# First rotation of a pairwise-product network read in place, with the start of the kernel reordered

## The chip, the cores and the metric

One Trainium2 chip, all 8 cores. Each core computes its own eighth of the batch, and no core waits for another. The metric is the device time in microseconds of the slowest core. The engines are TensorE (PE), VectorE (DVE), ScalarE (ACT), GpSimd (POOL) and SyncE (SP); POOL and SP do nothing here but issue transfers.

## What is computed

The input has 2048 rows of 40 fields of 8 numbers. A batch norm comes first, then a squeeze-and-excite gate, then all pairs of fields, once gated and once not, through three dense layers:

```python
x = (emb - bn_mean) * rsqrt(bn_var + BN_EPS) * bn_weight + bn_bias
V0 = x.reshape(B, 40, 8)
Z = V0.mean(axis=-1)
A = relu(relu(Z @ se_w1.T) @ se_w2.T)
Vse = V0 * A[:, :, None]
# bilinear(V) = (V @ w_bl.T)[:, I] * V[:, J] for the 780 pairs I < J
h = concatenate([bilinear(Vse), bilinear(V0)], axis=1).reshape(B, -1)   # 12480 columns
h = relu(h @ d_w1.T + d_b1)      # 1024
h = relu(h @ d_w2.T + d_b2)      # 512
return sigmoid(h @ d_w3.T + d_b3)
```

## The kernel before

A core holds its 256 batch rows as columns, and fields times embedding on the partitions. A *group* is 8 fields, 64 partitions, and there are five groups. A block of `v_tab` (the normalized x) is a pair of groups, `BLOCKS = [(0, 1), (2, 3), (4, 4), (1, 3), (3, 2)]`; `t_tab` holds x times w_bl for the first three blocks (`NATURAL`). Phase 0 works on the tables as they are, phase 1 on the gated ones.

The first dense layer is by far the most work: its 12480 input columns are cut into 98 tiles of 128. For every tile n, DVE makes the product of a left side (rows of t) and a right side (rows of v) in `praw` (`product(n)`, L470), ACT rounds it to `phi` (L387), and DVE takes the rest in `plo` (L482). The tile's 128x1024 weights `w` are loaded by POOL into a ring of six (L370), rounded by ACT into `whi` (L379), and DVE takes the rest in `wlo` (L474). TensorE then adds whi x phi (L652), wlo x phi (L655) and whi x plo (L658) into four banks, 12 matmuls of 512 columns for each tile. The rings of `whi`, `wlo` and `praw` have four buffers each, so ACT and DVE can be about three tiles ahead.

Which fields meet is set by the tile. A *cross* tile `("cross", ph, c, j, blk)` meets the groups of `LEFT[j]` with those of `BLOCKS[blk]`, the left side turned by c fields; there are five for every rotation c of 0 to 7. A *within* tile meets a group with itself turned. As DVE reads both sides from the same partitions, a left side that is turned, or that pairs groups as no block does, has to be copied by DMA: `left` is a ring of four rotations, filled by `load_left` (L293) from `t_tab`, or from rotation 2 on from `t_twice`, a doubled copy of `t_tab` (`load_twice`, L271). Rotation 1 (`SPLIT_ROTATION`) comes straight from `t_tab` in split pieces, eight transfers. `within` is filled by `load_within` (L303), eight transfers for a tile. In rotation 0 only j = 0 is read from `t_tab` in place; j = 1 and 2 are copied.

The order of the tiles is: rotation 0 (tiles 0 to 4), rotation 1 (5 to 9), within tile 10, rotation 2 (11 to 15), within tile 16, and so on. SP issues all copies in one written-out order, each behind its waits. DVE runs, from tile 2 on, `product(n + 1)`, `split_w(n)` (wlo), `split_feature(n)` (plo). ACT runs `round_w(n)`, `round_feature(n)`.

The start, in the order of the data: x arrives in two parts (blocks 0 and 1, then 2 to 4; L320, L321), is centred and scaled (`centre`, L513, and `normalize`, L517 on DVE or L398 on ACT), `project(blk)` on TensorE (L693) makes t, ACT copies it out of its bank into `t_tab` (`copy_t`, L391, which counts `t_ready`). `squeeze(blk)` (L602) starts the gate's small layers, `excite` (L609) ends them behind tile 8. Ten matmuls on zeros (L698) run first. The last three tiles are worked for the first half of the batch, then for the second, and L648 is in the last tile. The two small layers follow.

Of the kernel before, what the change touches and what calls it, by code (L numbers as in the profile page):

```python
# [16 lines left out]
P = 128  # L17
# [16 lines left out]
LEFT = [(0, 1), (0, 2), (3, 2)]  # L34
# [5 lines left out]
CROSS = [(0, 1), (0, 2), (0, 4), (1, 3), (2, 2)]  # L40

# [49 lines left out]
BN_ORDER = [0, 1, 2, 4, 3]  # L91

# [3 lines left out]
def build():  # L96
# [39 lines left out]
    left = sb("left", [P, LEFT_RING, len(LEFT), NB])  # L136
# [79 lines left out]
    rotations = sorted(crosses)  # L216

    def left_dmas(ph, c):
        return 3 if c == 0 else 8 if (ph, c) == SPLIT_ROTATION else 4
# [4 lines left out]
    def left_slot(ph, c):  # L224
        return rotations.index((ph, c)) % LEFT_RING

    def left_count(ph, c):
        at = rotations.index((ph, c))
        return 16 * sum(left_dmas(*r) for r in rotations[at % LEFT_RING:at + 1:LEFT_RING])
# [11 lines left out]
    def operands(n):  # L241
        tile, rows = TILES[n], rows_of(n)
        if tile[0] == "cross":
            _, ph, c, j, blk = tile
            if c == 0 and j == 0:

                t = t_tab[:, ph, 0, :] if n else bank[:, SMALL, 0:NB]
# [9 lines left out]
    with ctx, nc.Block() as block:  # L257

        @block.sync
        def _(sp):  # L260
# [13 lines left out]
            def load_left(ph, c):  # L274
                slot, signal = left_slot(ph, c), left_in[left_slot(ph, c)]
                at = rotations.index((ph, c))
                if at >= LEFT_RING:

                    sp.wait_ge(products, crosses[rotations[at - LEFT_RING]][-1] + 1)
# [40 lines left out]
            sp.dma_start(v_tab[:, 0, 0:2, :], x_rows[:, 0:2, :]).then_inc(x_in[0], 16)  # L320
# [3 lines left out]
            sp.wait_ge(t_ready, 2)  # L324
            load_left(0, 0)
# [3 lines left out]
            sp.wait_ge(twice_in[0], 64)  # L329
# [3 lines left out]
            sp.wait_ge(v_ready[2], 1)  # L333
            for n, tile in enumerate(TILES):
                if tile[0] != "cross":
                    load_within(n)
                elif crosses[tile[1], tile[2]][0] == n and (tile[1], tile[2]) > SPLIT_ROTATION:
                    _, ph, c, _, _ = tile
                    if (ph, c) == (1, 0):
                        sp.wait_ge(twice_in[1], 64)  # L340
                    load_left(ph, c)
# [31 lines left out]
        def _(act):  # L373
# [27 lines left out]

            act.wait_ge(warm_set, 1)
# [3 lines left out]
            round_w(0)  # L406
            normalize(2)
# [3 lines left out]
            copy_t(1)  # L411
# [36 lines left out]
        def _(dve):  # L448
            def product(n):
                tile, rows = TILES[n], rows_of(n)  # L450
                if tile[0] == "cross":
                    _, ph, c, j, blk = tile
                    if c == 0 and j == 0:
                        if n == 0:
                            dve.wait_ge(t_psum, 1)
                        elif ph == 0:
                            dve.wait_ge(t_ready, 1)
# [8 lines left out]
                if n >= P_RING:  # L466

                    dve.wait_ge(p_lo, n - P_RING + 1)
                a, b = operands(n)
# [59 lines left out]
            dve.wait_ge(x_in[0], 16)  # L529
            centre(0)  # L530
            dve.wait_ge(bn_step, 3)
            nc.vector.scalar_tensor_tensor(corr, sq, -0.5, inv, ALU.mult, ALU.mult).then_inc(bn_step, 1)
            centre(1)
# [275 lines left out]
```

## Time and profile before

| | |
|---|---|
| timed runs, median of 3 | 316.93 us (316.44 to 317.05) |
| profiled execution, slowest core (3), span | 338.8 us |
| profiled execution, the other die's cores, span | 306.8 to 313.4 us |
| core 5 (slowest of that die), span | 313.4 us |
| page, core 3: PE busy / DVE / ACT / POOL | 315.7 / 207.0 / 148.1 / 52.0 us |
| moved by DMA | 67.62 MB |

The profiled execution has no time of its own besides the spans of its cores: a span runs from a core's first to its last instruction, and the timed runs include what lies around it. The two dies differ in this execution, so the views below are of core 5 where not said otherwise. The profile gives for each instruction its start and length, and for idle time of an engine what released it ("<-DVE wlo"). "x2" behind a row is the number of instructions merged in it. The clock of TensorE is given as a share of full speed.

### The profile page before, as it was taken

Reading aid. Unit: us, or ns where it says so; the run is one execution under the profiler, and the core shown is the slowest. Engines: PE = TensorE matmul, PEld = TensorE weight load, DVE = VectorE, ACT = ScalarE, POOL = GpSimd, SP = SyncE. Lnnn points to the kernel's source line nnn. Section 1 sums busy time; section 2 is a strip of 40 time slices with the busy share of each in tenths; the row PEclk is TensorE's granted clock in tenths of the full one; section 3 lists DMA queues with packets and bytes.
Section 4 is the critical chain, followed back from the end, with each engine's and each line's share of the span. In section 5 each row is a group of like instructions: output and inputs, shape, how many; then the busy total and the mean of one; then the engine's idle time right before and its main releaser. Section 6 shows DMA issues by size and latency. Waiting matters only on the chain.

```text
span 338.8 us, 5161 instructions; the slowest of 8 cores (306.8 to 338.8 us)
## 1 busy us (share of the span) xinstructions
PE 315.7 (93%) x1285; PEld 256.3 (76%) x1285; DVE 207.0 (61%) x351; ACT 148.1 (44%) x224; POOL 52.0 (15%) x102
## 2 busy tenths in 40 slices
PE   5987959999999999999999999999999999999960
PEld 2565838888888888888887888888888888888850
DVE  4648359655655655665665565577789966662430
ACT  1746434344344344344344434444576655540200
POOL 2112102111111111111111111111111221000000
PEclk9797978888888888888888888899999999999995
DMA  6599839998998996754858684766965655300000
GB/s 164 150 286 277 301 97 294 311 248 251 287 280 268 301 292 220 266 169 172 266 177 266 219 269 144 235 199 200 263 201 188 209 198 189 126 0 0 2 1 0
DMA packets 31438, 67.62 MB, mean 200 GB/s; under 512 B 5293, under 2 KB 17202, under 8 KB 31410
## 3 DMA queue, kind: packets, MB, share of 16 engines
q0 software_dynamic: 14112, 51.39, 47.1%
q1 hardware_dynamic: 17298, 15.90, 18.6%
q8 instruction: 12, 0.20, 0.2%
q14 instruction: 16, 0.13, 0.2%
HBM read 55.34 MB, written 0.00 MB: 163 GB/s over the span
## 4 chain that ended last, share of the span: by engine, by line
PE 82%; DMA 7%; SPq 5%; issue 1%; DVE 1%; ACT 0%; DVEq 0%; ACTq 0%
PE bank L655 26%; PE bank L658 26%; PE bank L652 26%; DMA t_twice<-t_tab 3%; SPq L293 3%; DMA v_tab<-x_rows 2%; DMA within<-v_tab 2%; SPq L303 2%; PE bank L686 1%; PE bank L688 1%; PE bank L687 1%; SPq L271 1%; PE bank L677 1%; PE bank L641 0%; PE bank L639 0%
## 5 line engine op out<-in xcount | busy, mean ns | idle before, releaser
L474 DVE TENSOR_TENSOR wlo<-wraw,whi 128x1024 fp32r<-128x1024 f32 x98 | 119.9, 1224 | 85.4 <-ACT whi L379 85.4
L379 ACT ACTIVATE whi<-wraw 128x1024 fp32r<-128x1024 f32 x98 | 103.9, 1060 | 141.2 <-PE bank L658 129.0
L655 PE MATMUL bank<-wlo,phi 128*128 128x512 f32 x380 | 126.8, 417 | 7.6 <-DVE wlo L474 7.6
L652 PE MATMUL bank<-whi,phi 128*128 128x512 f32 x380 | 126.7, 417 | 0.0
L658 PE MATMUL bank<-whi,plo 128*128 128x512 f32 x380 | 126.4, 416 | 0.0
L655 PEld LDWEIGHTS bank<-wlo,phi 128*128 128x128 f32 x380 | 78.4, 207 | 24.8 <-issue 8.8
L652 PEld LDWEIGHTS bank<-whi,phi 128*128 128x128 f32 x380 | 78.0, 206 | 16.9 <-issue 0.8
L658 PEld LDWEIGHTS bank<-whi,plo 128*128 128x128 f32 x380 | 78.3, 206 | 16.4
L370 POOL DMA_DIRECT2D wraw<-w x98 | 51.8, 529 | 237.9 <-DVE wlo L474 236.6
L387 ACT ACTIVATE phi<-praw 128x256 fp32r<-128x256 f32 x97 | 38.9, 401 | 12.7 <-DVE praw L470 12.7
L482 DVE TENSOR_TENSOR plo<-praw,phi 128x256 fp32r<-128x256 f32 x97 | 40.5, 418 | 0.0
L470 DVE TENSOR_TENSOR praw<-left,v_tab 128x256 f32<-128x256 f32 x74 | 30.9, 418 | 7.1 <-DMA left<-t_tab 7.0
L470 DVE TENSOR_TENSOR praw<-within 128x256 f32<-128x256 f32 (+1 forms) x18 | 7.5, 418 | 9.0 <-DMA within<-v_tab 9.0
L686 PE MATMUL bank<-w2hi,h1hi 128*128 128x256 f32 (+1 forms) x24 | 7.8, 324 | 0.0
L441 ACT ACTIVATE h1hi<-bank 128x512 fp32r<-128x512 f32 x4 | 2.2, 596 | 12.6 <-PE bank L677 12.6
L687 PE MATMUL bank<-w2lo,h1hi 128*128 128x256 f32 (+1 forms) x24 | 7.7, 319 | 0.0
L688 PE MATMUL bank<-w2hi,h1lo 128*128 128x256 f32 (+1 forms) x24 | 7.6, 318 | 0.0
L580 DVE SCALAR_TENSOR_TENSOR h1lo<-bank,h1hi 128x512 fp32r<-128x512 f32 x4 | 2.6, 686 | 5.7 <-ACT h1hi L441 5.7
L698 PE MATMUL bank<-idle 128*128 128x512 bf16 x10 | 4.0, 580 | 1.9 <-DVE idle L506 1.9
L569 DVE TENSOR_TENSOR w2lo<-w2raw,w2hi 128x512 fp32r<-128x512 f32 x8 | 5.5, 684 | 0.0
L686 PEld LDWEIGHTS bank<-w2hi,h1hi 128*128 128x128 f32 x24 | 4.6, 190 | 0.5 <-issue 0.2
L436 ACT ACTIVATE w2hi<-w2raw 128x512 fp32r<-128x512 f32 x8 | 4.9, 616 | 0.0
(67 smaller groups left out, 67.3 us busy)
## 6 DMA issues: line engine op xcount, KB each, us to landing
wraw<-w POOLq DMA_DIRECT2D x98, 512.0 KB, 5.5
left<-t_twice SPq DMA_DIRECT2D x26, 128.0 KB, 5.0
w2raw<-w SPq DMA_DIRECT2D x8, 256.0 KB, 6.9
left<-t_twice SPq DMA_DIRECT2D x26, 64.0 KB, 5.0
t_twice<-t_tab SPq DMA_DIRECT2D x8, 128.0 KB, 6.5
within<-t_tab SPq DMA_DIRECT2D x10, 56.0 KB
within<-v_tab SPq DMA_DIRECT2D x10, 56.0 KB
b1s<-b SPq DMA_DIRECT2D x1, 512.0 KB, 6.1
```

The costliest lines, as they stand in the source:

```text
L370: pool.dma_start(wraw[:, n % W_RAW, :], w1[n]).then_inc(w_in[n % W_RAW], 16)
L379: nc.scalar.activation(whi[:, n % W_RING, :], wraw[:, n % W_RAW, :], ACT.Copy).then_inc(w_hi, 1)
L387: nc.scalar.activation(phi[0:rows, n % P_RING, :], praw[0:rows, n % P_RING, :], ACT.Copy).then_inc(p_hi, 1)
L470: nc.vector.tensor_tensor(praw[0:rows, n % P_RING, :], a, b, ALU.mult).then_inc(products, 1)
L474: nc.vector.tensor_tensor(wlo[:, n % W_RING, :], wraw[:, n % W_RAW, :], whi[:, n % W_RING, :].bitcast(f32), ALU.subtract).then_inc(w_lo, 1)
L482: nc.vector.tensor_tensor(dst, praw[0:rows, slot, :], phi[0:rows, slot, :].bitcast(f32), ALU.subtract).then_inc(p_lo, 1)
L652: nc.tensor.matmul(h1_bank(bt, h), whole, w[0][h], start=False, stop=False)
L655: nc.tensor.matmul(h1_bank(bt, h), whole, w[1][h], start=False, stop=False)
L658: last = nc.tensor.matmul(h1_bank(bt, h), lo, w[0][h], start=False, stop=False)
L686: nc.tensor.matmul(dst, hi, w2hi[:, k, cols], start=k == 0, stop=False)
L687: nc.tensor.matmul(dst, hi, w2lo[:, k, cols], start=False, stop=False)
L688: last = nc.tensor.matmul(dst, lo, w2hi[:, k, cols], start=False, stop=k == KT2 - 1)
```

## The change

Rotation 0 (in both phases) uses another list of tiles, `CROSS_IN_PLACE`, all of whose left sides can be read in place: t_tab block 0 for two of them, block 1 for two, and for the fifth (left groups 0 and 2, right groups 1 and 3) the product is made in two halves of 64 partitions, both read from partitions 0 to 63 of the tables and written to the two halves of `praw`. `left` then serves rotations 1 to 7 only. Beside that the start is written in another order: x's first part is issued by ACT, the loads of w of tiles 1 and 2 wait for the two parts of x, `copy_t(1)` comes before `copy_t(0)`, rotation 1's copies are issued in two steps behind them, the first within tile's copies come before the wait for `t_twice` and before rotation 2's, squeezes 0 and 1 stand behind tile 0, and DVE runs `split_w(n)`, `split_feature(n)`, `product(n + 1)`.

```diff
-LEFT = [(0, 1), (0, 2), (3, 2)]
+LEFT = [(0, 1), (0, 2), (3, 2), (2, 3)]
+SHIFTED = 3
+CROSS_IN_PLACE = [(0, 1), (0, 2), (0, 4), (1, 3), (3, 2)]
-            tiles += [("cross", ph, c, j, blk) for j, blk in CROSS]
+            tiles += [("cross", ph, c, j, blk) for j, blk in (CROSS if c else CROSS_IN_PLACE)]
+T_ORDER = [1, 0, 2]
...
# operands(n)
+            if n == 0:
+                t = bank[:, SMALL, 0:NB]
+            elif c == 0:
+                t = t_tab[:, ph, 0 if j == 0 else 1, :]
# SP, load_left
-                for h, g, j, n in LEFT_RUNS[1:] if c == 0 else LEFT_RUNS:
-                    if c == 0:
-                        runs = [(0, group_rows(t_tab, ph, g, 0, HALF))]
-                        n, j = (1, 1) if (h, g) == (0, 0) else (n, j)
-                    elif (ph, c) == SPLIT_ROTATION:
+                for h, g, j, n in sorted(LEFT_RUNS, key=lambda run: run[1] < 2):
+                    if (ph, c) == SPLIT_ROTATION:
+                        sp.wait_ge(t_ready, T_ORDER.index(g // 2) + 1)
...
# SP, in order
-            sp.dma_start(v_tab[:, 0, 0:2, :], x_rows[:, 0:2, :]).then_inc(x_in[0], 16)
-            sp.wait_ge(t_ready, 2)
-            load_left(0, 0)
             load_left(0, 1)
             load_twice(0)
-            sp.wait_ge(twice_in[0], 64)
             sp.wait_ge(t_ready, NATURAL)
...
+            load_within(withins[0])
+            sp.wait_ge(twice_in[0], 64)
+            load_left(0, 2)
# POOL
+                if 1 <= n <= 2:
+                    pool.wait_ge(x_in[n - 1], 16)
# ACT
+            act.dma_start(v_tab[:, 0, 0:2, :], x_rows[:, 0:2, :]).then_inc(x_in[0], 16)
...
             round_w(0)
+            copy_t(1)
             normalize(2)
             act.wait_ge(products, 1)
             copy_t(0)
-            copy_t(1)
# DVE, product(n)
+                if tile[0] == "cross" and tile[2] == 0 and tile[3] == 1:
+                    if ph == 0:
+                        dve.wait_ge(v_ready[len(BLOCKS) - 1], 1)
+                    for h in range(2):
+                        last = nc.vector.tensor_tensor(praw[h * HALF:(h + 1) * HALF, n % P_RING, :], t_tab[0:HALF, ph, h, :],
+                                                       v_tab[0:HALF, ph, NATURAL + h, :], ALU.mult)
# DVE, in order
-            dve.wait_ge(scaled, 1)
-            dve.wait_ge(centred, 2)
-            normalize(0)
-            normalize(1)
-            dve.wait_ge(x_in[1], 16)
-            centre(2)
+            for blk in range(2):
+                centre(blk)
+                dve.wait_ge(scaled, 1)
+                dve.wait_ge(centred, blk + 1)
+                normalize(blk)
...
             product(0)
-            centre(4)
             split_feature(0)
+            dve.wait_ge(x_in[1], 16)
+            centre(2)
             split_w(0)
+            centre(4)
             product(1)
+            centre(3)
             for n in range(1, NT):
-                if 1 < n < NT - 1:
-                    product(n + 1)
                 split_w(n)
                 split_feature(n)
-                if n == 1:
-                    centre(3)
-                    product(2)
+                if n < NT - 1:
+                    product(n + 1)
# PE
             project(1)
-            squeeze(0)
-            squeeze(1)
...
                     project(2)
+                    squeeze(0)
+                    squeeze(1)
                     squeeze(2).then_inc(squeeze_psum, 1)
```

On SP the copies of rotation 0 (three), rotation 1 (eight), `t_twice` (four) and the first of the first within tile stand like this before:

```order
L293 DMA left<-t_tab 64x256
L293 DMA left<-t_tab 64x2x256
L293 DMA left<-t_tab 64x256
L293 DMA left<-t_tab 56x256
...
L293 DMA left<-t_tab 8x256
L271 DMA t_twice<-t_tab 64x2x256 x4
L303 DMA within<-t_tab 56x256 [waits twice_in0,t_ready,v_ready0,v_ready1,v_ready2]
```

And in the changed kernel:

```order
L297 DMA left<-t_tab 56x2x256 [waits t_ready]
L297 DMA left<-t_tab 8x2x256
L297 DMA left<-t_tab 56x256 [waits t_ready]
...
L277 DMA t_twice<-t_tab 64x2x256 x4
L307 DMA within<-t_tab 56x256 [waits t_ready,v_ready0,v_ready1,v_ready2]
...
L307 DMA within<-v_tab 8x256
L297 DMA left<-t_twice 64x2x256 [waits twice_in0]
```

Rotation 0's three copies are gone, and the wait for `t_twice` (`twice_in0`) has moved from the first within copy to rotation 2's first copy.

On DVE, the steps of tiles 2 to 5 before, from `product(2)` on:

```order
L470 TENSOR_TENSOR praw<-t_tab,v_tab 128x256 [waits t_ready,v_ready4]
L470 TENSOR_TENSOR praw<-left,v_tab 128x256 [waits left_in0,v_ready3]
L474 TENSOR_TENSOR wlo<-wraw,whi 128x1024 [waits w_hi]
L482 TENSOR_TENSOR plo<-praw,phi 128x256 [waits p_hi]
L470 TENSOR_TENSOR praw<-left,v_tab 128x256 [waits left_in0,v_ready2,p_lo]
L474 TENSOR_TENSOR wlo<-wraw,whi 128x1024 [waits w_hi]
L482 TENSOR_TENSOR plo<-praw,phi 128x256 [waits p_hi]
L470 TENSOR_TENSOR praw<-left,v_tab 128x256 [waits left_in1,v_ready1,p_lo]
```

And in the changed kernel, again from `product(2)`:

```order
L487 TENSOR_TENSOR praw<-t_tab,v_tab 128x256 [waits t_ready,v_ready4]
L491 TENSOR_TENSOR wlo<-wraw,whi 128x1024 [waits w_hi]
L499 TENSOR_TENSOR plo<-praw,phi 128x256 [waits p_hi]
L482 TENSOR_TENSOR praw<-t_tab,v_tab 64x256 [waits t_ready,v_ready3,v_ready4]
L482 TENSOR_TENSOR praw<-t_tab,v_tab 64x256
L491 TENSOR_TENSOR wlo<-wraw,whi 128x1024 [waits w_hi]
L499 TENSOR_TENSOR plo<-praw,phi 128x256 [waits p_hi]
L487 TENSOR_TENSOR praw<-t_tab,v_tab 128x256 [waits t_ready,v_ready2,p_lo]
L491 TENSOR_TENSOR wlo<-wraw,whi 128x1024 [waits w_hi]
L499 TENSOR_TENSOR plo<-praw,phi 128x256 [waits p_hi]
L487 TENSOR_TENSOR praw<-left,v_tab 128x256 [waits left_in0,v_ready1,p_lo]
```

Products 3 and 4 wait for no copy, and every product from 3 on stands behind wlo and plo of the tile before it.

## Rows read from the trace of the kernel before

**Rows 1.** The list of cores: span, mean granted clock of TensorE.

```profile
core 5: 313.4 us, clock 0.973
...
die 0 (median of its cores): 337.2 us, clock 0.886
die 1 (median of its cores): 312.7 us, clock 0.977
```

**Rows 2.** The same stretch of core 3, then of core 5; PEclk stands third from the end.

```profile
50.00:210.00 160.00, 160.00 (x605) 131.65 (x605) 100.63 (x163) 69.87 (x103) 27.97 (x53) 0.81 0.82 248
...
50.00:210.00 160.00, 160.00 (x704) 131.49 (x703) 114.22 (x182) 80.76 (x119) 32.07 (x61) 1.00 0.97 276
```

**Rows 3.** Stretches of core 5: length, busy PE PEld DVE ACT POOL, PEclk, DMA share, GB/s.

```profile
0.00:6.00 6.00, 4.12 (x10) 1.31 (x10) 2.01 (x9) 1.69 (x3) 1.91 (x7) 1.00 0.49 121
6.00:10.00 4.00, 2.38 (x10) 0.99 (x9) 2.36 (x9) 1.40 (x2) 0.00 (x0) 1.00 1.02 328
25.00:35.00 10.00, 9.15 (x33) 7.45 (x34) 9.62 (x17) 7.28 (x13) 2.63 (x5) 0.83 0.95 291
40.00:50.00 10.00, 7.19 (x27) 5.57 (x27) 7.18 (x15) 4.10 (x6) 1.19 (x3) 0.83 0.68 167
```

**Rows 4.** Waits of core 5: us in total, times, longest us.

```profile
ACT whi L379 <- PE bank L658: 107.1, 83, 1.6
...
PE bank L655 <- DVE wlo L474: 5.3, 3, 2.8
```

**Rows 5.** TensorE's rows of core 5; the last two are core 6's.

```profile
9.98 1.17 PE L619 MATMUL bank<-whi,phi 128*128 128x512 f32 x4 [0.46 <-DVE phi L545]
...
13.62 0.59 PE L602 MATMUL bank<-v_tab,head 64*5 64x256 f32 x2
14.14 0.73 PE L652 MATMUL bank<-whi,phi 128*128 128x512 f32 x2
...
25.85 0.70 PE L655 MATMUL bank<-wlo,phi 128*128 128x512 f32 x2 [1.98 <-DVE wlo L474]
...
36.64 0.62 PE L652 MATMUL bank<-whi,phi 128*128 128x512 f32 x2
...
38.00 0.62 PE L652 MATMUL bank<-whi,phi 128*128 128x512 f32 x2
...
L648 PE MATMUL bank<-whi,plo x4: 388/389/393, 282.6 to 288.3; 128*128 128x512 f32 x4
...
15.07 0.73 PE L652 MATMUL bank<-whi,phi 128*128 128x512 f32 x2
...
L648 PE MATMUL bank<-whi,plo x4: 389/393/400, 284.9 to 290.5; 128*128 128x512 f32 x4
```

**Rows 6.** ACT's and DVE's rows of core 5, start and length first.

```profile
8.11 1.06 ACT L379 ACTIVATE whi<-wraw 128x1024 fp32r<-128x1024 f32 x1 [4.43 <-DMA wraw<-w]
...
5.84 0.41 DVE L513 TENSOR_SCALAR v_tab<-v_tab,head 128x256 f32<-128x256 f32 x1 [1.60 <-DMA v_tab<-x_rows]
...
9.42 0.42 DVE L545 TENSOR_TENSOR phi<-bank,v_tab 128x256 fp32r<-128x256 f32 x1
...
24.15 0.42 DVE L470 TENSOR_TENSOR praw<-left,v_tab 128x256 f32<-128x256 f32 x1 [4.00 <-DMA left<-t_tab]
...
42.82 0.43 DVE L470 TENSOR_TENSOR praw<-within 128x256 f32<-128x256 f32 x1 [7.71 <-DMA within<-v_tab]
```

**Rows 7.** SP's issues of core 5: start, length with its waits between them.

```profile
11.06 8.49 SPq L293 DMA_DIRECT2D left<-t_tab  x11
19.59 2.69 SPq L271 DMA_DIRECT2D t_twice<-t_tab  x4
29.86 1.60 SPq L303 DMA_DIRECT2D within<-t_tab  x2
...
36.31 2.62 SPq L293 DMA_DIRECT2D left<-t_twice  x4
```

**Rows 8.** DMA issues of core 5: KB of one, median us to landing.

```profile
wraw<-w POOLq DMA_DIRECT2D x98, 512.0 KB, 6.4
```

More of the change, by code:

```diff
@@ L135, in build @@
     t_twice = sb("t_twice", [P, PHASES, 2, 2, NB])
-    left = sb("left", [P, LEFT_RING, len(LEFT), NB])
+    left = sb("left", [P, LEFT_RING, SHIFTED, NB])
     within = sb("within", [P, WITHIN_RING, 2, NB])
@@ L216, in build @@
     rotations = sorted(crosses)
+    shifted = [r for r in rotations if r[1]]
     def left_dmas(ph, c):
-        return 3 if c == 0 else 8 if (ph, c) == SPLIT_ROTATION else 4
+        return 8 if (ph, c) == SPLIT_ROTATION else 4
     def within_dmas(tile):
@@ L224, in left_slot @@
     def left_slot(ph, c):
-        return rotations.index((ph, c)) % LEFT_RING
+        return shifted.index((ph, c)) % LEFT_RING
     def left_count(ph, c):
-        at = rotations.index((ph, c))
-        return 16 * sum(left_dmas(*r) for r in rotations[at % LEFT_RING:at + 1:LEFT_RING])
+        at = shifted.index((ph, c))
+        return 16 * sum(left_dmas(*r) for r in shifted[at % LEFT_RING:at + 1:LEFT_RING])
     def within_slot(n):
@@ L244, in operands @@
             _, ph, c, j, blk = tile
-            if c == 0 and j == 0:
-                t = t_tab[:, ph, 0, :] if n else bank[:, SMALL, 0:NB]
+            if n == 0:
+                t = bank[:, SMALL, 0:NB]
+            elif c == 0:
+                t = t_tab[:, ph, 0 if j == 0 else 1, :]
             else:
@@ L275, in load_left @@
                 slot, signal = left_slot(ph, c), left_in[left_slot(ph, c)]
[L276 removed]
+                at = shifted.index((ph, c))
                 if at >= LEFT_RING:
[L279 to L285 removed]
+                    sp.wait_ge(products, crosses[shifted[at - LEFT_RING]][-1] + 1)
+                for h, g, j, n in sorted(LEFT_RUNS, key=lambda run: run[1] < 2):
+                    if (ph, c) == SPLIT_ROTATION:
+                        sp.wait_ge(t_ready, T_ORDER.index(g // 2) + 1)
                         runs = [(0, group_rows(t_tab, ph, g, c * EMB, HALF - c * EMB)),
@@ L333, in _ @@
             sp.wait_ge(v_ready[2], 1)
+            load_within(withins[0])
+            sp.wait_ge(twice_in[0], 64)
+            load_left(0, 2)
             for n, tile in enumerate(TILES):
                 if tile[0] != "cross":
-                    load_within(n)
-                elif crosses[tile[1], tile[2]][0] == n and (tile[1], tile[2]) > SPLIT_ROTATION:
+                    if n != withins[0]:
+                        load_within(n)
+                elif crosses[tile[1], tile[2]][0] == n:
                     _, ph, c, _, _ = tile
-                    if (ph, c) == (1, 0):
+                    if (ph, c) == (1, 1):
                         sp.wait_ge(twice_in[1], 64)
-                    load_left(ph, c)
+                    if c and (ph, c) > (0, 2):
+                        load_left(ph, c)
                     at = rotations.index((ph, c))
@@ L452, in product @@
                     _, ph, c, j, blk = tile
[L453 to L457, printed above, removed]
+                    if n == 0:
+                        dve.wait_ge(t_psum, 1)
+                    elif c == 0:
+                        if ph == 0:
+                            dve.wait_ge(t_ready, 2)
                     else:
@@ L468, in product @@
                     dve.wait_ge(p_lo, n - P_RING + 1)
+                if tile[0] == "cross" and tile[2] == 0 and tile[3] == 1:
+                    if ph == 0:
+                        dve.wait_ge(v_ready[len(BLOCKS) - 1], 1)
+                    for h in range(2):
+                        last = nc.vector.tensor_tensor(praw[h * HALF:(h + 1) * HALF, n % P_RING, :], t_tab[0:HALF, ph, h, :],
+                                                       v_tab[0:HALF, ph, NATURAL + h, :], ALU.mult)
+                    last.then_inc(products, 1)
+                    return
                 a, b = operands(n)
```

4 lines of the change are left out of this document (1 added, 3 removed).

## The prediction

> **What bounds the kernel now.** I read the list of cores first [rows 1]. The profiled execution has one die at a mean clock of 0.886 that ended near 337.2 us, and one at 0.977 that ended at 312.7. Between 50 and 210 us core 3 was granted 0.81 and core 5, at the same work, 1.00 [rows 2]. The timed runs have a median of 316.9 us, which fits die 1. So the sum is made on core 5, the slowest of that die: span 313.4 us, and 316.9 - 313.4 = 3.5 us around it, which I hold fixed.
>
> Next the rows of stretches. In those 160 us TensorE of core 5 is busy without a break at full clock, DVE 114 and ACT 81 us of them [rows 2], and the waits show ACT idle 107 us for TensorE [rows 4]. So from 50 us on the end is a fixed train of matmuls. Six of them take 36.64 to 38.00, 1.36 us, 0.2267 each, 2.72 us a tile [rows 5]. From tile 1's first matmul (14.14) to the first of L648 (282.6) there are 1138 starts (93 tiles of 12, one of 8, and 14 of the last three tiles) and three of half length of `excite`, together 1138 x 0.2267 + 3 x 0.113 = 258.3 us. The trace has 282.6 - 14.14 = 268.5. **10.2 us are lost after tile 1**, nearly all before 50 us [rows 5].
>
> Where they go: DVE waits for copies, for the last time 7.71 us before product 10 (42.82), and before that for product 5 until 24.15 and shortly for product 3 [rows 6]. As a product stands ahead of `wlo` of its own tile or the one before, TensorE is idle before L655 three times, 5.3 us together [rows 4]. After the second and third time it runs at half clock (1.2 GHz) for a while: a mean of 0.83 over 25 to 35 and over 40 to 50 us [rows 3], which lacks 0.17 x 10 = 1.7 us each. 5.3 + 3.4 = 8.7; the other 1.5 I put to the restarts, where a matmul's record runs past the next start. I use the 10.2, which needs none of that.
>
> The copies are late because of SP's queue: it starts at 11.06, issues eleven left copies in 8.49 us and four t_twice copies until 22.28, then waits for their landing until 29.86 before it issues anything for the first within tile [rows 7].
>
> **The change, part by part.**
>
> *Rotation 0 in place.* Product 3 becomes two products of 64 partitions. A product of 128 takes 0.42 us [rows 6]; half the partitions may cost half or all of that, so the two add 0 to 0.42 us of DVE, twice in the kernel. I take 0.4, as 256 columns stay 256 columns. It lies in DVE's idle time; with that gone, it would be 0.8. Products 3 and 4 then wait only for t_tab and v_tab. The first stall goes, and so do three issues of 0.77 (8.49 / 11) ahead of rotation 1.
>
> *Rotation 1's copies.* SP may start when t_tab block 1 is copied, which ACT now does right behind whi of tile 0, near 9.4 us (below), not 11.06. Eight issues of 0.77 end at 15.6. Before, the product could start 4.6 us after the last of the eleven was issued (19.55 to 24.15), so now at 20.2. From product to its tile's first L655 it took 1.7 us (24.15 to 25.85) [rows 5, 6], and two matmuls of whi stand before that one, so a product is needed 1.25 us before its tile. Tile 5 stands at 14.2 + 4 x 2.72 = 25.1, the product is needed by 23.8. Margin 3.6 us: the second stall goes.
>
> *First within tile ahead of the t_twice landing.* t_twice is issued from 15.6 to 18.3 (2.69 us for four), the eight within copies until 24.8 (29.86 to 36.31 before, 6.45), and they may be used 6.5 us later as before (36.31 to 42.82): 31.3. Needed: 14.2 + 9 x 2.72 + 0.3 - 1.25 = 37.7. Margin 6.4: the third stall goes. What is late next would be rotation 2's left sides. t_twice was seen landed 7.6 us after its last issue (22.28 to 29.86), so near 25.9; four issues until 28.5 and 4.6 us of way give 33.1, needed near 40. SP's later copies are as much earlier.
>
> *Start.* Before, the first tile began at 9.98, behind phi (9.42), which stood behind centre(2) and x's second part. Now DVE needs only the first part (5.84) and four short steps and has phi ready to start near 7.6. Then the bound is whi of tile 0: its w landed at 8.11, ACT takes 1.06 us, 9.17 [rows 6]. With the loads of tiles 1 and 2 held back, head, x and the first w are 1.27 MB by their shapes. 121 GB/s up to 6 us is 0.73 MB, and the other 0.54 at 328 GB/s end at 7.65 [rows 3]. So the first matmul comes between 8.8 (w earlier) and 9.2 (w as before); I take 9.0, 1.0 us gained. That x's first part is issued by ACT gains nothing by itself here, since w is later.
>
> *Squeezes behind tile 0.* Squeezes 0 and 1 ran ahead of tile 0 in TensorE's idle time. Behind project(2) each costs what squeeze(2) does, 13.62 to 14.14, 0.52 us [rows 5]: +1.04 on the path. Tile 1 comes at 9.0 + (14.14 - 9.98) + 1.04 = 14.2, against 14.14. **The start nets nothing** on core 5. Core 6 began tile 1 at 15.07 and may gain up to 0.8.
>
> *Loads of w held back.* Tile 1's is issued at 5.8. Bounds for its landing: by bytes, 0.52 MB more at 328 GB/s, 9.2; by the median way of a load, 6.4 us [rows 8], 12.2. I take 11, since it has less beside it than the median one. Then whi, v_tab block 4 and phi follow by 13.1, in time for 14.2; at 12.2 phi is at 14.3 and tile 1 loses 0.1, plo some more. Tile 3's load is issued with wlo of tile 0, now near 10.4, lands near 17, and is needed by 19.
>
> *DVE's order.* Product n+1 now stands behind wlo and plo of tile n: a late copy no longer holds up the tile in hand. Past 50 us ACT runs ahead until TensorE frees a buffer [rows 4], so it changes nothing there. Phase 1's first rotation loses three copies that nothing waited for.
>
> **Sum** on core 5: 313.4 - 10.2 (stalls) - 1.0 (first tile) + 1.04 (squeezes) = 303.2; with 3.5 around it 306.7. I forecast **306.8 us**, 3.2% faster. Bounds: another core may set the time, as core 6 loses 284.9 - 15.07 - 258.3 = 11.5 [rows 5] and 0.8 at its start: down to 304.5. Late first loads cost 0.2 to 1.5: up to 308.5.
>
> **Rivals.**
>
> 1. *One stall stays.* Rotation 1's copies still cross the loads of w, which with them fill 0.95 of the DMA engines at 291 GB/s [rows 3]. If they need over 8.2 us from the last issue (4.6 before and a margin of 3.6), or w of tiles 1 and 2 comes 2 us late, TensorE stops once: 1 to 2.8 us idle and 1.7 of half clock, 309.5 to 311.3. For: this margin is the smallest of the three. Against: fewer copies stand ahead of them.
> 2. *The copies only queue earlier.* If bandwidth and not the queue set the landings, issuing sooner lands nothing sooner, and only the first, short stall goes: 314 to 316. Against: a share of 0.68 in 40 to 50 us, where DVE waited for within copies that were issued one by one.
> 3. *Slower.* Without the early pauses die 1 runs as dense from 14 us as from 50 on, and a limit could take it to 0.81 as it took die 0. The price is die 0's median less die 1's, 337.2 - 312.7 = 24.5 us: 306.8 + 24.5 = 331. It decides once about 66 of such 160 us have used up the 10.1 us. For: all of die 0 fell. Against: die 1 ran the same train for 160 us at 1.00 with nothing to pause it [rows 2]. The Trainium skill (TensorE: Matmul & The Clock Gate, Seeing it yourself) says that a die falls to 13/16 of its clock within 5 to 20 us of a third core starting dense matmuls, for as long as they last. Die 0's 0.81 agrees with it, die 1's 1.00 does not; by the rule alone the time would be this rival's.
>
> **How the numbers follow.** Forecast 0.70 (its own range 304.5 to 308.5), rival 1 0.18, rival 2 0.07, rival 3 0.05. The range 304.5 to 311 takes in the forecast and nearly all of rival 1. A measurement tells 0.2% (0.6 us) from no change. Faster: 0.70 + 0.18 + 0.05 of rival 2 = 0.93; same: 0.02; slower: 0.05.
>
> **What would show it.** Right: no wait of DVE for left or within in the first 50 us, no idle time before L655's successor, clock 1.00 from tile 1 on, tile 1 at 14.2, give or take 0.5, the first matmul of L648's successor near 272.5; SP's first left issue near 9.4, its first within issue near 18.3. Wrong: a clock under 1 after 15 us (rival 1), copies issued early that land as late as before (rival 2), 0.81 on a die that had 1.00 (rival 3), or tile 1 past 15.

## The result and the profile after

The changed kernel took **312.84 us** (median of 4 runs, 312.15 to 313.59), against 316.93 (median of 3, 316.44 to 317.05) for the kernel before on the same chip. The ratio is 0.9866 (95% interval 0.9837 to 0.9895): 1.3% faster, where 3.2% and 306.8 us were forecast. The time lies outside the range, on the side of a smaller gain. Executions in which one die ran below the clock of the other, or that took over 1.5% longer than the kernel's fastest, are left out of all times, ranges and ratios here, which on the chip of kernels e to k leaves none of the kernel before, so these are set against the changed one's 312.84.

The list of cores of the changed kernel (span, mean granted clock of TensorE; the execution took 312.15 us) answers to [rows 1]:

```profile
core 0: 310.6 us, clock 0.980
core 1: 303.1 us, clock 0.990
...
core 5: 307.0 us, clock 0.976
...
core 7: 301.9 us, clock 0.985
die 0 (median of its cores): 306.7 us, clock 0.982
die 1 (median of its cores): 305.6 us, clock 0.978
```

The cores do the same work and end 8.7 us apart. Core 5, on which the sum was made, ended at 307.0 where the sum said 303.2, and it isn't the core that sets the time.

The stretches of core 5 (length, busy PE PEld DVE ACT POOL, clock, DMA share, GB/s), for [rows 3] and the second of [rows 2]:

```profile
0.00:6.00 6.00, 4.13 (x10) 1.31 (x10) 1.84 (x8) 1.69 (x3) 1.23 (x6) 1.00 0.60 122
6.00:10.00 4.00, 1.36 (x5) 0.60 (x4) 3.22 (x11) 0.41 (x1) 0.73 (x2) 0.88 0.87 287
10.00:18.00 8.00, 7.10 (x20) 4.59 (x20) 4.15 (x8) 4.72 (x10) 1.59 (x3) 0.64 0.56 178
18.00:50.00 32.00, 32.00 (x143) 26.54 (x143) 26.21 (x47) 19.28 (x30) 7.36 (x14) 1.00 1.03 285
50.00:210.00 160.00, 160.00 (x703) 131.45 (x703) 113.73 (x181) 81.78 (x120) 31.67 (x61) 1.00 0.93 274
```

From 18 to 50 us TensorE has no gap and its clock is 1.00; the mean of 0.83 in two stretches of before and the waits for wlo [rows 4] are gone. From 10 to 18 us the clock is 0.64, where it was 1.00 before.

TensorE's start on core 5, then its first L663 of the last tile, for [rows 5] (start, length; the bracket is the idle time before it):

```profile
7.58 0.67 PE L708 MATMUL bank<-v_tab,diag 128*128 128x256 f32 x2 [1.57 <-DVE v_tab L534]
8.43 0.67 PE L708 MATMUL bank<-v_tab,diag 128*128 128x256 f32 x2 [0.17 <-DVE v_tab L534]
10.90 2.04 PE L634 MATMUL bank<-whi,phi 128*128 128x512 f32 x4 [1.80 <-ACT whi L386]
12.74 1.91 PE L634 MATMUL bank<-whi,plo 128*128 128x512 f32 x4
14.45 1.72 PE L634 MATMUL bank<-wlo,phi 128*128 128x512 f32 x4
16.01 0.59 PE L708 MATMUL bank<-v_tab,diag 128*128 128x256 f32 x2
16.54 1.55 PE L617 MATMUL bank<-v_tab,head 128*5 128x256 f32 x6
18.02 0.73 PE L667 MATMUL bank<-whi,phi 128*128 128x512 f32 x2
...
L663 PE MATMUL bank<-whi,plo x4: 388/389/393, 277.4 to 283.0; 128*128 128x512 f32 x4
```

Here is the loss. Tile 0 starts at 10.90, not at 9.98 as before or 9.0 as forecast, and its twelve matmuls need 5.1 us (10.90 to 16.01), where before they and project(2) together took 3.6 (9.98 to 13.62) [rows 5] and so 3.1 alone (project(2) starts at 13.10). The first four take 2.04 instead of 1.17: that is TensorE at the lower of its two clocks, 1.2 GHz. Tile 1 starts at 18.02, 3.9 us later than before.

ACT's and DVE's first rows on core 5, for [rows 6]:

```profile
9.59 1.06 ACT L386 ACTIVATE whi<-wraw 128x1024 fp32r<-128x1024 f32 x1 [4.14 <-DMA wraw<-w]
```

```profile
4.98 0.17 DVE L537 TENSOR_SCALAR bn_work<-head 128x5 f32<-128x5 f32 x1 [2.53 <-DMA head<-head_rows]
...
6.50 0.41 DVE L530 TENSOR_SCALAR v_tab<-v_tab,head 128x256 f32<-128x256 f32 x1
...
8.45 0.42 DVE L560 TENSOR_TENSOR phi<-bank,v_tab 128x256 fp32r<-128x256 f32 x1 [0.17 <-DVE v_tab L534]
```

The tile's w landed at 9.59 (8.11 before), and `head`, the first thing DVE needs, at 4.98. And SP's issues with the wait at its end, for [rows 7]:

```profile
11.01 7.22 SPq L297 DMA_DIRECT2D left<-t_tab  x8
18.27 2.76 SPq L277 DMA_DIRECT2D t_twice<-t_tab  x4
21.32 1.62 SPq L307 DMA_DIRECT2D within<-t_tab  x2
...
27.90 3.05 SPq L297 DMA_DIRECT2D left<-t_twice  x4
```

```profile
SPq L366 <- DMA out<-y_out: 9.2, 1, 9.2
```

The within copies start at 21.3, where they started at 29.86, and tile 10 found them. The last row is the wait of core 5 for the second output transfer to land. In the same execution core 0 waited 13.1 us for it and core 7 6.1. Those 7.0 us are most of the 8.7 between these two cores' spans; the rest is the start (tile 1 at 17.75 and 16.02).

### The profile page after: what moved, and what is told of

Same layout as the page of the kernel before. It is cut to its first block, busy times and chain, and to the rows that moved or that the text cites. A ratio compares the mean times of both kernels' runs of the same rounds, so it can differ in the third digit from the quotient of the medians.

```text
span 310.6 us, 5161 instructions; the slowest of 8 cores (301.9 to 310.6 us)
## 1 busy us (share of the span) xinstructions
PE 290.4 (94%) x1285; PEld 236.0 (76%) x1285; DVE 208.1 (67%) x353; ACT 148.0 (48%) x224; POOL 52.1 (17%) x102
## 4 chain that ended last, share of the span: by engine, by line
PE 91%; DMA 3%; ACT 0%; issue 0%; DVE 0%; DVEq 0%; ACTq 0%; POOLq 0%
PE bank L667 28%; PE bank L670 28%; PE bank L673 28%; DMA wraw<-w 3%; PE bank L634 1%; PE bank L701 1%; PE bank L703 1%; PE bank L702 1%; PE bank L692 1%; PE bank L617 0%; PE bank L656 0%; PE bank L654 0%; ACT whi L386 0%; PE bank L661 0%; PE bank L662 0%
## 5 line engine op out<-in xcount | busy, mean ns | idle before, releaser
L667 PE MATMUL bank<-whi,phi 128*128 128x512 f32 x380 | 117.2, 390 | 0.0
L670 PE MATMUL bank<-wlo,phi 128*128 128x512 f32 x380 | 117.1, 389 | 0.0
L673 PE MATMUL bank<-whi,plo 128*128 128x512 f32 x380 | 117.0, 389 | 0.0
L667 PEld LDWEIGHTS bank<-whi,phi 128*128 128x128 f32 x380 | 71.1, 188 | 15.3 <-issue 0.8
L670 PEld LDWEIGHTS bank<-wlo,phi 128*128 128x128 f32 x380 | 71.3, 188 | 15.0 <-issue 0.2
L673 PEld LDWEIGHTS bank<-whi,plo 128*128 128x128 f32 x380 | 71.3, 188 | 14.9
L487 DVE TENSOR_TENSOR praw<-left,v_tab 128x256 f32<-128x256 f32 x70 | 29.3, 418 | 1.1 <-DMA left<-t_tab 1.1
L592 DVE TENSOR_TENSOR h<-bank,b1s 128x512 f32<-128x512 f32 x4 | 2.6, 686 | 3.4 <-PE bank L663 3.4
```

Of the source, the lines that this page charges most:

```text
L487: nc.vector.tensor_tensor(praw[0:rows, n % P_RING, :], a, b, ALU.mult).then_inc(products, 1)
L667: nc.tensor.matmul(h1_bank(bt, h), whole, w[0][h], start=False, stop=False)
L670: nc.tensor.matmul(h1_bank(bt, h), whole, w[1][h], start=False, stop=False)
L673: last = nc.tensor.matmul(h1_bank(bt, h), lo, w[0][h], start=False, stop=False)
```

## The experiments

To compare kernels I use means over the cores, worked out from each kernel's one profile (for before only cores 4 to 7, the second die of [rows 1]): the start of tile 0's first matmul, of tile 1's, of the last tile's first L663 (L648 before), the time from there to the end of the span ("tail"), and "loss", which is what lies between tile 1 and the last tile beyond the 258.3 us of matmuls. My theory after the result: all three stalls went, the start gave 3 us back, and the output's landing hides part of the rest. The rival: the stalls went only in part, and the start doesn't matter.

| kernel | time us | tile 0 | tile 1 | last tile | tail | loss |
|---|---|---|---|---|---|---|
| before | 316.93 | 10.60 | 14.77 | 282.9 | 28.5 | 9.8 |
| changed | 312.84 | 10.68 | 17.44 | 276.8 | 29.1 | 1.1 |
| a_x_on_sp | 310.31 | 9.91 | 15.78 | 275.3 | 28.4 | 1.2 |
| b_squeeze_first | 309.84 | 11.10 | 15.32 | 274.9 | 29.8 | 1.3 |
| c_no_hold | 312.55 | 10.55 | 17.20 | 276.6 | 30.2 | 1.0 |
| d_start_back | 308.69 | 10.20 | 14.17 | 273.7 | 28.5 | 1.3 |
| e_filler | 310.84 | 11.07 | 16.36 | 275.9 | 28.9 | 1.2 |
| g_within_behind_twice | 313.19 | 11.30 | 18.39 | 278.4 | 30.1 | 1.7 |
| h_dve_order_back | 313.78 | 11.00 | 17.45 | 277.2 | 30.5 | 1.4 |
| k_out_rows | 299.26 | 10.08 | 14.10 | 274.6 | 22.0 | 2.2 |
| l_in_place_alone | 317.09 | 11.11 | 15.98 | 281.6 | 30.3 | 7.3 |
| m_within_first_alone | 317.14 | 11.03 | 15.24 | 280.8 | 30.0 | 7.3 |
| p_before_out_rows | 309.12 | 10.92 | 15.49 | 283.7 | 22.0 | 9.9 |
| q_after_out_rows | 302.57 | 11.05 | 18.33 | 277.7 | 22.0 | 1.1 |

The times are medians. Kernels a to d ran on one chip, e to k on another, l to q on a third. The kernel before itself took 318.9 us (3 runs, 316.67 to 321.13) on the first of these and 319.0 (11 runs, 315.2 to 319.82) on the third, so times are best compared on one chip. By the time alone only d stands clear of c (the changed kernel but for an edit that does nothing); for a and b the evidence is in the rows of the start.

**a_x_on_sp: x's first part issued by SP again, the rest of the change kept.**

```diff
+            sp.dma_start(v_tab[:, 0, 0:2, :], x_rows[:, 0:2, :]).then_inc(x_in[0], 16)
-            act.dma_start(v_tab[:, 0, 0:2, :], x_rows[:, 0:2, :]).then_inc(x_in[0], 16)
```

> The changed kernel with x's first part issued by SP again, between head and x's second part. Theory 1 (three queues share the bandwidth, so that x on ACT's queue makes head and tile 0's w late): head is used near 3.5 us and not 4.3 to 5.3, whi of tile 0 starts near 8.6 and not 9.4, tile 1 comes 0.8 to 1.5 us earlier, time about 0.3 to 0.5% under the changed kernel's 312.8 (311.5). Rival (w of tile 0 is late for the bytes ahead of it, whatever queue they are on): whi within 0.2 us of the changed kernel's, time the same.

Measured: 310.31 us (308.66 to 311.7), 0.9732 of before (0.9642 to 0.9821). DVE's first use of head and ACT's first w on core 1:

```profile
3.22 0.17 DVE L537 TENSOR_SCALAR bn_work<-head 128x5 f32<-128x5 f32 x1 [0.78 <-DMA head<-head_rows]
```

```profile
8.57 1.06 ACT L387 ACTIVATE whi<-wraw 128x1024 fp32r<-128x1024 f32 x1 [4.88 <-DMA wraw<-w]
```

Over the cores head is used at 3.35 instead of 4.85, w at 8.60 instead of 9.38, and tile 1 starts 1.7 us earlier. On a's own chip c, which has x on ACT, uses them at 4.94 and 9.25. x on its own queue was moved beside head and w and made both late, the one by 1.5 us and the other by 0.7 to 0.8. Of the 1.7 us only 0.8 are tile 0's start (10.68 to 9.91). The other 0.9 is clock: the changed kernel ran the start of tile 0 at 1.2 GHz on all eight cores, a ran all of it at 2.4 GHz on cores 2 and 3, here core 2:

```profile
9.53 1.16 PE L634 MATMUL bank<-whi,phi 128*128 128x512 f32 x4 [1.11 <-ACT whi L387]
```

**b_squeeze_first: squeezes 0 and 1 ahead of tile 0 again.**

```diff
             project(1)
+            squeeze(0)
+            squeeze(1)
...
-                    squeeze(0)
-                    squeeze(1)
                     squeeze(2).then_inc(squeeze_psum, 1)
```

> The changed kernel with squeezes 0 and 1 ahead of tile 0 again. Theory 2 (behind tile 0 they cost 1.04 us, and ahead of it they also shorten TensorE's idle time, so that tile 0 runs at half clock less often): from tile 0's first matmul to tile 1's 4.2 us as before the change and not 6.3 to 7.5, time 1.5 to 3 us less (310.5). Rival (the clock of tile 0 has to do with when it starts, not with the squeezes): 1.0 us less at most, tile 0 at half clock as often.

Measured: 309.84 us (308.97 to 313.3), 0.9745 of before (0.9644 to 0.9846). TensorE of core 5:

```profile
8.19 1.03 PE L617 MATMUL bank<-v_tab,head 128*5 128x256 f32 x4
10.73 1.16 PE L634 MATMUL bank<-whi,phi 128*128 128x512 f32 x4 [1.51 <-ACT whi L386]
11.73 1.09 PE L634 MATMUL bank<-whi,plo 128*128 128x512 f32 x4
12.66 1.07 PE L634 MATMUL bank<-wlo,phi 128*128 128x512 f32 x4
...
14.62 0.73 PE L667 MATMUL bank<-whi,phi 128*128 128x512 f32 x2
```

Tile 0's fours take 1.1 us here instead of 1.7 to 2.0, though the first doesn't start earlier; core 3 still has the lower clock in them (from tile 0 to tile 1 5.88 us). Over the cores it is 4.23 us from tile 0 to tile 1 instead of 6.76: by e, below, about 1.04 for the two squeezes and 1.5 for the clock. So the squeezes did two things where they stood: they ran at no cost, and they kept TensorE at work ahead of tile 0.

**c_no_hold: the loads of w of tiles 1 and 2 no longer wait for x.**

```diff
-                if 1 <= n <= 2:
-                    pool.wait_ge(x_in[n - 1], 16)
```

> The changed kernel without the wait of tile 1's and 2's loads for x. Theory (the hold keeps bytes away from head, x and tile 0's w): x's second part lands up to 1 us later, which nothing needs before 9 us, and whi of tile 0 within 0.3 us of the changed kernel's: the same time within 0.5 us. Rival (the hold costs, since tile 1's load is late): tile 1 earlier by more than 0.5 us and the time with it.

Measured: 312.55 us (310.35 to 314.23), 0.9802 of before (0.9701 to 0.9903), the changed kernel's time within the scatter (on another chip). w of tile 0 is used at 9.25 instead of 9.38 and tile 1 starts 0.2 earlier. Holding these loads back bought nothing; what makes the first w late isn't the next two.

**d_start_back: a, b and c together.**

> The changed kernel with all three of these undone: x's first part on SP, squeezes 0 and 1 ahead of tile 0, no hold of tiles 1 and 2. If the start is what the forecast missed, tile 1 comes near 14 us instead of 16.0 to 18.3, the stalls after it stay away, and the time is about 3 us under the changed kernel's: 309.5 to 310. If it stays at 312 to 313, the missing gain is elsewhere (in the last stretch, behind the last matmul).

Measured: 308.69 us (306.36 to 310.06), 0.9667 of before (0.9573 to 0.9762). Tile 1 starts at 14.17, which is where I had forecast it for the changed kernel, and the loss is still 1.3. So the stalls don't need the later tile 1 to go. On the same chip c, the changed kernel but for its idle edit, took 312.55: the old start is 3.9 us better by the time and 3.0 by tile 1 (17.20 to 14.17).

**e_filler: four matmuls on zeros between project(1) and tile 0**, the squeezes left behind tile 0. Their result is used nowhere.

```diff
             project(1)
+            for _ in range(4):
+                nc.tensor.matmul(bank[:, SQUEEZE, :], idle[:, 0:P], idle[:], start=True, stop=True)
```

> The changed kernel with four idle matmuls on zeros (as in the ten of the start) between project(1) and tile 0. Theory (part of what squeezes 0 and 1 did ahead of tile 0 was to shorten TensorE's idle time, without which tile 0 runs at half clock): tile 0 to tile 1 falls from 6.3 to 7.1 to about 5.2 us on most cores, and the time by about 1 us of the changed kernel's 312.8. Rival (the half clock of tile 0 has nothing to do with the idle time before it): tile 0 to tile 1 as before, the time the same or up to 0.8 us more, since the four stand before tile 0.

Measured: 310.84 us (310.51 to 312.96). TensorE of core 0:

```profile
8.36 1.03 PE L718 MATMUL bank<-idle 128*128 128x512 bf16 x4
11.06 1.15 PE L634 MATMUL bank<-whi,phi 128*128 128x512 f32 x4 [1.68 <-ACT whi L386]
...
15.87 0.73 PE L667 MATMUL bank<-whi,phi 128*128 128x512 f32 x2
```

From tile 0 to tile 1 it is 5.28 us over the cores instead of 6.76. That is 1.5 us of clock won back, and the squeezes' 1.05 remains (5.28 - 4.23). So it is work ahead of tile 0 that helps, and not the squeezes as such. The filler isn't enough on every core. On cores 0, 2, 3 and 4 all of tile 0 ran at 2.4 GHz, in 4.81 to 4.83 us, so the lower clock costs the changed kernel nearer 2 us (6.76 - 4.8). On core 1 it is 5.80 and on core 7 6.43. Core 1 shows that the idle time ahead of the projections (1.55 us, behind the ten matmuls on zeros) counts too: its filler already runs at the lower clock, and tile 0 with it, only 0.27 us behind.

```profile
9.68 1.91 PE L718 MATMUL bank<-idle 128*128 128x512 bf16 x4
11.87 2.05 PE L634 MATMUL bank<-whi,phi 128*128 128x512 f32 x4 [0.27 <-ACT whi L386]
```

**g_within_behind_twice: the first within copies wait for t_twice again.**

```diff
-            load_within(withins[0])
             sp.wait_ge(twice_in[0], 64)
+            load_within(withins[0])
             load_left(0, 2)
```

> The changed kernel with the first within tile's copies behind the wait for t_twice again. If that wait made the third stall (forecast's step), the within copies are issued from about 30 us on instead of 21.5, product 10 comes near 43 instead of 38, TensorE stops once for 2 to 4 us and runs at half clock after it: 3 to 5 us over the changed kernel, near 317. Rival (with rotation 0's copies gone SP is early enough anyway): no wait for within, the time the same.

Measured: 313.19 us (311.74 to 313.8), about the changed kernel's time. The within copies were issued at 27.5 on core 0 and at 29.4 on core 7. DVE then waits for them on both, but only on core 7 long enough to matter:

```profile
DVE praw L487 <- DMA within<-v_tab: 3.7, 1, 3.7
DVE praw L487 <- DMA left<-t_twice: 2.7, 1, 2.7
```

Core 7's loss is 5.2 us, the mean's 1.7. I had expected the third stall on all cores, which was wrong. In l, below, the same copies are issued at 28.12 on core 0 and waited for 6.6 us, with tile 1 there at 14.29 instead of 18.74: the changed kernel's late start hides most of this stall. What DVE's order adds to that isn't separated.

**h_dve_order_back: DVE makes product(n + 1) ahead of wlo and plo again.**

```diff
             for n in range(1, NT):
+                if 1 < n < NT - 1:
+                    product(n + 1)
                 split_w(n)
                 split_feature(n)
-                if n < NT - 1:
-                    product(n + 1)
+                if n == 1:
+                    product(2)
```

> The changed kernel with DVE's old order, product n+1 ahead of wlo and plo of tile n. Forecast's step (no copy is late now, so it costs nothing): the time within 0.5 us of the changed kernel's and no new wait of TensorE on wlo beyond 0.3 us. Rival (product 5 still waits 1.1 us for its left side, and ahead of wlo of tile 4 that reaches TensorE): a stall of 0.5 to 1 us and half clock behind it, 1 to 3 us more.

Measured: 313.78 us (312.57 to 314.2). On core 0 DVE waits 3.1 us for a left copy and TensorE stands 1.1 us in two waits for wlo; on cores 2 and 3 it stands 0.4 each. The loss rises to 1.4 in the mean (2.7 on core 0). So the expectation of no new stop missed on three cores. The order guards against a late copy, for less than 1 us once the copies are early.

**l_in_place_alone and m_within_first_alone: one half of the change each, on the kernel before.** l has the list `CROSS_IN_PLACE`, the product in two halves and `left` without rotation 0. m has only SP's new order, the first within tile ahead of the wait for `t_twice`.

```diff
# m_within_first_alone
-            sp.wait_ge(twice_in[0], 64)
             sp.wait_ge(t_ready, NATURAL)
...
+            load_within(withins[0])
+            sp.wait_ge(twice_in[0], 64)
```

> The kernel before with rotation 0 in place (both phases) and nothing else: its start, SP's order, the wait for t_twice and DVE's order stay. SP still starts near 11 us, eight copies end at 17.3, t_twice at 20.0 and is landed near 27.6, the within copies are issued until 34 and usable at 40.5, where they are needed by 37.7. Forecast's step (stall 1 and 2 go, stall 3 stays about 2.8 us and half clock behind it): from tile 1 to the last tile 5 to 6 us more than the bare train instead of 7 to 11.5, of which 1.1 is no stall; time near 313. Rival (bandwidth sets the landings): product 5 still waits till 24 us and the time stays over 315.

> The kernel before with the first within tile's copies issued ahead of the wait for t_twice and nothing else; rotation 0 is still copied. Forecast's step (that wait alone makes stall 3): within is issued 22.3 to 28.7 and usable near 35, stalls 1 and 2 stay, from tile 1 to the last tile 5 to 6 us more than the bare train; time near 313. Rival (stall 3 comes from all of SP's lateness): product 10 still waits for within.

Measured: l 317.09 us (315.79 to 319.42), 0.9966 of before (0.9918 to 1.0014); m 317.14 us (312.99 to 317.68), 0.9922 (0.9864 to 0.998). Near 313 was expected of both. The loss is 7.3 in both, from 9.8, where the whole change leaves 1.1. The waits of core 3 of l, then of core 4 of m:

```profile
DVE praw L481 <- DMA within<-v_tab: 7.0, 1, 7.0
PE bank L666 <- DVE wlo L485: 5.7, 2, 3.8
DVE praw L481 <- DMA left<-t_tab: 4.3, 1, 4.3
```

```profile
DVE praw L472 <- DMA left<-t_tab: 7.3, 2, 3.7
PE bank L657 <- DVE wlo L476: 6.6, 3, 2.8
DVE praw L472 <- DMA left<-t_twice: 3.7, 1, 3.7
```

In place alone takes away the first stall and leaves the third. The second, which I had expected to go with it, stays on seven of the eight cores: DVE waits 2.5 to 4.4 us for rotation 1's copies, and TensorE stops for 0.2 to 3.3 us between 25 and 28 us. Only core 0 is without it. The new order of SP alone leaves the first two and ends the wait for within. But rotation 2's copies now stand behind the within copies, and on five cores DVE waits 1.1 to 3.7 us for them (`t_twice`) and TensorE stops again, between 43 and 49 us. Either half recovers 2.5 us (p, the kernel before with another output on this chip, has 9.9), and the whole change 8.7. No run has the two halves alone together: the whole change also starts SP's copies earlier (over the cores at 10.1 us in d and 11.9 in l) and has DVE's new order. So what takes the second stall isn't separated; h bounds DVE's order, once the rest is there, to less than 1 us.

**k_out_rows, p_before_out_rows, q_after_out_rows: the output as two rows of 512 bytes** (k on d, p on the kernel before, q on the changed one). TensorE turns `y_out` by one transpose, DVE copies it out, and one transfer writes it.

```diff
-            for bt in range(BTILES):
-                sp.wait_ge(y_ready, bt + 1)
-                sp.dma_start(out[bt], y_out[:, bt:bt + 1]).then_inc(out_done, 16)
+            sp.wait_ge(y_copied, 1)
+            sp.dma_start(out.rearrange("b p o -> b (p o)"), y_row[:]).then_inc(out_done, 16)
...
+            nc.vector.tensor_scalar(y_row[:], turned_bank(0)[0:BTILES, 0:P], 1.0, 0.0, ALU.mult, ALU.add)
...
+            pe.wait_ge(y_ready, BTILES)
+            nc.tensor.transpose(turned_bank(0)[0:BTILES, 0:P], y_out[:], ident[:]).then_inc(y_turned, 1)
```

> The kernel of d_start_back with the output turned by one transpose on TensorE and written in one transfer of two rows of 512 B in place of two transfers of 128 pieces of 4 B. Theory (the slowest core is set by how long the last output transfer takes to land, 6 to 13 us by core in the traces): the last wait falls to 2 to 4 us on every core, the spread of the spans from 6 us to 2, and the time by 3 to 6 us, to 303 to 305. Rival (the landing has a fixed cost that the size doesn't change, or the cores wait for each other at the end): the time within 1 us of d_start_back's 308.7, or above it by the 0.8 us of the added steps.

> The kernel before with the output turned and written as two rows, as in k_out_rows. If the landing of the last transfer sets the slowest core, the spans of undisturbed cores lie at their last tile plus 22 (302 to 307) and the time falls from 316.9 to about 307.5.

> The changed kernel with the output turned and written as two rows. With the last landing taken out of both, the change is worth what the last tiles' starts say, 276.8 against 282.9 on average of the second die, 6 us: 301 to 301.5 here against 307.5 for p_before_out_rows. Rival (the change is worth 4 us whatever the end): 303.5.

Measured: k **299.26 us** (298.04 to 299.8), p 309.12 (307.99 to 310.68), q 302.57 (301.89 to 303.4). The wait for the output and three spans of k:

```profile
SPq L368 <- DMA out<-y_row: 0.8, 1, 0.8
```

```profile
core 0: 295.7 us, clock 0.999
...
core 3: 297.6 us, clock 0.999
...
core 7: 296.7 us, clock 1.000
```

The wait was between 5.7 and 10.5 us in d, between 6.1 and 13.1 in the changed kernel, and is 0.8 to 0.9 now. The tail is 21.9 to 22.1 on every core, and k's cores end within 1.9 us of each other. It is worth 9.4 us between d and k (two chips) and 9.9 on one chip (the kernel before 319.0, p 309.12, 0.9719 of it, 0.9653 to 0.9784). It also makes the change itself readable: p to q is 309.12 to 302.57, **6.5 us**, against 4.1 where the slow output ended the run. The last tile's start says 6.1 (282.9 to 276.8), or 6.0 between p and q. k is the fastest kernel of this study, 5.6% under the kernel before and 4.3% under the changed one (other chips). Its loss is 2.2 and not 1.1: with tile 1 at 14.1, DVE waits again for left copies, 1.8 and 1.2 us on one core, so of the margins of the forecast not much is left.

## Why the prediction was right and where it was wrong

**The stalls: right, 1.1 us too large.** All three are gone: on all eight cores TensorE is busy 257.00 of the 257 us from 19 to 276, at a clock of 1.00. From tile 1 to the last tile there are 259.4 us left on core 5 (277.4 - 18.02) against 258.3 worked out. This 1.1 stands in every kernel without stalls, so it is part of the train. The 10.2 us should have been 9.1; over cores 4 to 7 the loss went from 9.8 to 1.1, 8.7 us. Where I wrote "the other 1.5 I put to the restarts", I had no row for it. The last tile's first L663 at 277.4, where 272.5 was named, is this 1.1 and the start's 3.8. That SP's issues came 1.6 to 3.0 us later than worked out (11.01 for 9.4, 21.32 for 18.3) did no harm, since tile 1 was later too. The margin of 3.6 us for rotation 1 was too large: it took the 4.6 us from the last issue to the product from core 5 alone, and where DVE waits it is 5.1 to 6.1 us in d and up to 7.1 in l. Beside that DVE still waited for a left copy on cores 0 (1.1 us) and 3 (0.4) of the changed kernel, which the forecast had excluded; TensorE didn't stop.

**The start: the step that failed.** "The start nets nothing" had two terms. The first was mis-sized, and the second left out what the clock does. Tile 1 past 15 had been named as a sign of being wrong, and it came at 18.02.

- *First tile -1.0.* I had the first w land at 7.65 to 8.11, from its bytes at the rate of the stretch. It landed at 9.59, and tile 0 started at 10.90 for 9.0, 1.9 us of the miss. Two things were wrong. The 7.65 rested on the held-back loads bringing w forward, and c shows that they don't. And I had written that x's first part on ACT's queue gains nothing; it costs. Experiment a takes it back: head 1.5 us earlier, w 0.8, tile 1 1.7, and then tile 0 does start earlier than before, by 0.7 over the cores (10.60 to 9.91). Core 5 of before was also the one whose first w came earliest on its die (8.11, the mean is 8.53). The Trainium skill (DMA: Bandwidth & Descriptors, Issuing engines are not separate DMA queues) says that transfers started by several engines interleave on the same 16 DMA engines, and that only the time to issue is saved. The rows agree that they share: x's first part itself landed sooner (the load of w behind it is issued at 5.17 in the changed kernel and at 6.37 in a), but what the kernel needed first, head and w, landed later.
- *Squeezes +1.04.* The 1.04 for their own time was right: experiments b and e differ by 1.05 over the cores (5.28 - 4.23), and by 0.95 on the cores that ran all of tile 0 at 2.4 GHz. I had costed the move at TensorE's time at full clock. The matmuls ahead of tile 0 were also what TensorE did while w was on its way; without them it ran tile 0 at 1.2 GHz. That is 1.5 us more than b over the cores, and on core 5 the other 1.9 us of the miss: 7.12 us from tile 0 to tile 1, where 4.16 + 1.04 was forecast. I had named half clock as the price after a stall in the middle [rows 3] and didn't ask it of the gap that I made myself.

Together tile 1 came at 18.02 on core 5 instead of 14.2, by 3.8 us.

**The end: the second step that failed.** "3.5 us around it, which I hold fixed" came from a median and a span of another execution. In the changed kernel's own execution it is 312.15 - 310.6 = 1.6. The 3.5 held something else: which core's output lands last. On core 5 of before, the row was in the trace, and I didn't use it:

```profile
SPq L361 <- DMA out<-y_out: 10.4, 1, 10.4
```

That wait is 5.7 to 14.3 us by core and execution in the kernels with the old output, so the slowest of eight cores is mostly the one with the unlucky output, and a gain on all cores comes through only in part.

**The sum again**, on the execution of 312.15: 303.2 forecast for core 5, +3.8 (start), +1.1 (loss left), -1.2 (core 5's tail 29.6 and not 30.8) gives its 307.0 but for rounding; core 0 ended 3.6 later by its output (13.1 against 9.2), and 1.6 around it stands for 3.5. So 307.0 + 3.6 + 1.6 = 312.2.

**The rivals.** None of the three came. Rival 1 (one stall stays) had a time near the measured one (309.5 to 311.3) by another mechanism; in the changed kernel core 0 has a single wait for left of 1.1 us, and core 5 none. Experiment g gives rival 1 on core 7 only. Rival 2 falls for within, whose copies are issued earlier in m and no longer waited for. It falls for rotation 1 too: l's last issue ends 2.0 us earlier than that of m and p on the same chip (18.56 over the cores for 20.55 and 20.57), and product 5 comes 1.4 and 1.8 us earlier (24.60 for 25.98 and 26.42). That gain is too small to end the second stall by itself. Rival 3: in the changed kernel's profile all eight cores ran 50 to 210 us at 1.00 without a gap. The Trainium skill (TensorE: Matmul & The Clock Gate, Seeing it yourself) has 13/16 of the clock once three cores of a die run dense matmuls; this profile, with four on each die, doesn't agree with it.

The range was too narrow for a reason that can be named. It had 0.2 to 1.5 us for late first loads, nothing for the clock of tile 0 and nothing for the output. Its lower bound of 304.5 had no sum: with core 5 at 303.2, another core that sets the time can only make it longer.

## What to carry to other kernels

Before work is moved out of an engine's idle time, ask what the engine does instead: idle time ahead of a dense stretch cost 1.5 to 2 us of half clock here, more than the 1.04 us of the moved work, and four idle matmuls bought 1.5 of it back. Read the wait for the last transfer on each core before anything is costed: where it differs by 7 us between cores, it sets the time, hides part of every gain, and is worth mending first. Stalls behind one queue of copies hang together: with one half of the change each edit looked worth 2.5 us, the whole change was worth 8.7, and putting the within copies first made the next copies late. So look at the waits of all cores behind each edit, and not at one core's.

## What was not expected of the hardware

- An output of 2 x 128 pieces of 4 bytes made SP wait 6.1 to 13.1 us behind its issue, by core within one execution; 2 rows of 512 bytes made it wait 0.8 to 0.9. The rows come in one transfer and the pieces in two, and which of the two counts isn't separated. The Trainium skill (DMA: Bandwidth & Descriptors, Specifications) has 512 bytes as the least size of a transfer at full rate, below which the engine reads, modifies and writes; the size of the effect at the end of a kernel is these rows'.
- One more queue in the first microseconds moved `head` from 3.35 to 4.85 us and the first w from 8.60 to 9.38 (kernel a against the changed one). The rate up to 6 us was 121 GB/s before [rows 3] and 122 after (core 5), so I read it as another sharing of the same rate.
- A product of 64 partitions takes 0.42 us, as long as one of 128 [rows 6]: on core 0 of the changed kernel the two together are this row.

```profile
19.83 0.84 DVE L482 TENSOR_TENSOR praw<-t_tab,v_tab 64x256 f32<-64x256 f32 x2
```

What stays open: why the output of small pieces lands after 6 us on one core and 13 on another, how much of the first w's delay on core 5 (9.59 for 8.11) is x's queue and how much the execution's scatter (l, m and p, with the old start, use w at 9.3 on their chip), why tile 0 ran at the lower clock on some cores and not on others of the same kernel, and which part of the change takes the second stall.
